# Attention block on eight cores: other warm-up products on TensorE, and three moves in the order of work

**Profiler page.** The page is one execution under the profiler, slowest core; times in us unless marked ns, Lnnn a source line. Parts: engine busy times, 40 slices in busy tenths (PEclk is TensorE's granted clock), DMA queues, the critical chain, the costliest instruction groups (busy, mean ns, idle before and its releaser), DMA issues.

```text
span 221.5 us, 3336 instructions; the slowest of 8 cores (217.7 to 221.5 us)
## 1 busy us (share of the span) xinstructions
PE 208.2 (94%) x1226; PEld 110.0 (50%) x1226; DVE 171.2 (77%) x218; ACT 165.8 (75%) x182; POOL 58.0 (26%) x30
## 2 busy tenths in 40 slices
PE   2899999999999999999999999999999999889991
PEld 2677857554334544555655455554554333245340
DVE  2685544995899889993999399958996599699662
ACT  2267696998798979896888699884779599676800
POOL 8518662402500260008000530017000800250000
PEclk9999999998899999999999999889999999999999
DMA  6926440333300032331000033330031000000112
GB/s 169 310 95 229 183 161 3 142 144 145 142 1 3 0 142 98 142 141 53 0 4 0 8 139 142 144 145 0 0 98 75 20 3 0 1 0 0 41 57 95
DMA packets 10260, 18.12 MB, mean 82 GB/s; under 512 B 1280, under 2 KB 2304, under 8 KB 10240
## 3 DMA queue, kind: packets, MB, share of 16 engines
q1 hardware_dynamic: 9808, 17.33, 22.2%
q10 hardware_dynamic: 432, 0.53, 0.7%
HBM read 3.18 MB, written 2.10 MB: 24 GB/s over the span
## 4 chain that ended last, share of the span: by engine, by line
PE 68%; DVE 14%; ACT 8%; issue 4%; DMA 2%; SPq 1%; POOL 0%; DVEq 0%; ACTq 0%; POOLq 0%
PE st L984 22%; PE po L997 20%; PE pj L825 9%; ACT probs L545 7%; PE pj L924 6%; DVE acc_v L758 4%; PE pj L890 3%; DMA xs<-x 2%; PE st L924 2%; PE po L924 1%; DVE scaled L602 1%; PE pj L1056 1%; DVE scratch L676 1%; PE po L890 1%; DVE scratch L681 1%
## 5 line engine op out<-in xcount | busy, mean ns | idle before, releaser
L545 ACT ACTIVATE probs<-st,neg_bound 128x1024 f32<-128x1024 f32 x124 | 131.9, 1116 | 28.8 <-PE st L984 26.8
L758 DVE TENSOR_TENSOR acc_v<-acc_v,probs 128x2048 f32<-128x2048 f32 x35 | 80.0, 2287 | 2.6 <-ACT probs L545 0.9
L984 PE MATMUL st<-qs,ks 128*128 128x512 f32 x244 | 76.3, 428 | 0.5 <-ACT probs L545 0.3
L439 POOL TENSOR_TENSOR acc_g<-probs 128x1024 f32<-128x1024 f32 x16 | 38.1, 2400 | 122.0 <-ACT probs L545 106.1
L997 PE MATMUL po<-probs,v 128*32 128x512 f32 x512 | 65.1, 614 | 0.0
L984 PEld LDWEIGHTS st<-qs,ks 128*128 128x128 f32 x244 | 41.3, 192 | 41.0 <-ACT probs L545 28.8
L997 PEld LDWEIGHTS po<-probs,v 128*32 128x32 f32 x512 | 12.7, 110 | 29.7 <-issue 28.3
L758 DVE TENSOR_TENSOR acc_v<-acc_g,probs 128x2048 f32<-128x2048 f32 x8 | 18.3, 2284 | 2.9 <-POOL acc_g L439 2.9
L712 DVE SCALAR_TENSOR_TENSOR part_l<-pj,vec,part_h 128x512 fp32r<-128x512 f32 x12 | 9.0, 747 | 10.4 <-ACT part_h L458 10.4
L676 DVE STREAM_TRANSPOSE scratch<-pj 128x512 f32<-128x512 f32 x7 | 5.0, 712 | 9.7 <-PE pj L890 9.7
L1005 PE MATMUL st<-group_mean 128*128 128x128 f32 x26 | 7.6, 455 | 5.2 <-DMA xs<-x 4.9
(11 more groups left out here) (147 smaller groups left out, 207.3 us busy)
## 6 DMA issues: line engine op xcount, KB each, us to landing
qs<-part_h SPq DMA_DIRECT2D x16, 256.0 KB, 2.5
ks<-part_h SPq DMA_DIRECT2D x12, 256.0 KB, 2.5
qs<-part_l SPq DMA_DIRECT2D x8, 256.0 KB, 2.5
ks<-part_l SPq DMA_DIRECT2D x6, 256.0 KB, 2.5
out<-xs SPq DMA_DIRECT2D x3, 512.0 KB, 4.0
xs<-x SPq DMA_DIRECT2D x1, 1024.0 KB, 7.4
ks<-oh SPq DMA_DIRECT2D x4, 256.0 KB, 2.7
xs<-x SPq DMA_DIRECT2D x2, 256.0 KB, 4.3
```

What stands on the lines that cost most here:

```text
L439: nc.gpsimd.tensor_tensor(acc_g[:, hs, :], probs[:, (T - 1) % RING, hs, :], probs[:, T % RING, hs, :], ALU.add).then_inc(added_g, 1)
L545: nc.scalar.activation(probs[:, T % RING, 2 * h:2 * h + 2, :], score_pairs[pair_of_scores(2 * T + h)], ACT.Exp, bias=neg_bound[:, g:g + 1] ...
L758: nc.vector.tensor_tensor(acc_v[:, :, :], before[:, :, :], probs[:, T % RING, :, :], ALU.add).then_inc(added_v, 1)
L984: ins = nc.tensor.matmul(score_pairs[pair_of_scores(k)][:, j, :], ks[:, g, 2 * e + j, P * m:P * m + P], qs[:, g, 2 * e + j, HALF * h:HALF ...
```

**Starting point.**

| what | value |
|---|---|
| time, median of 3 runs | 221.4 us (221.25 to 221.56) |
| the profiled execution: its own time | 223.27 us |
| its span on the slowest core (core 1) | 221.5 us |
| spans of the 8 cores | 217.7 to 221.5 us |
| mean granted TensorE clock, core 0, 1, 3 | 0.966, 0.974, 0.984; the other cores 1.000 |
| PE, DVE, ACT, POOL busy | 94%, 77%, 75%, 26% |

**Computes.**

```python
# x: (16, 256, 32, 32) float32; C = 256, 8 heads of d = 32, 8 groups, N = 1024
xn = _group_norm(x, gn_scale, gn_bias).reshape(B, Cc, N)
q = jnp.einsum('oc,bcn->bon', wq, xn) + bq[None, :, None]      # k and v likewise
attn = jnp.einsum('bhcn,bhcm->bhnm', q, k) * (1.0 / jnp.sqrt(jnp.float32(d)))
attn = jax.nn.softmax(attn, axis=-1)
out = jnp.einsum('bhnm,bhcm->bhcn', attn, v).reshape(B, Cc, N)
out = jnp.einsum('oc,bcn->bon', wo, out) + bo[None, :, None]
return x + out.reshape(B, Cc, H, W)
```

**Patch.** The job lists move the norm of the last query part in the first body from step 12 to step 11. The addition of tile 18 on VectorE comes one step later, behind the drains of that step and ahead of the rest. In the last body the products with the values run singly in the pair of steps 26 and 27 (they ran in twos) and in twos at steps 30 and 31 (they ran singly). The warm-up products take zeros of VectorE's first memset in bf16, 128 x 128 against 256 columns, in the place of float32 128 x 128 against 128 columns. 36 of them start when the zeros are set, ahead of x; 6 follow the arrival of x; 3 the mean; 9 the variance; 4 and 5 the later waits (before: 4, 3, 1, 2, 1, 2).

```diff
-    (10, 7, ("norm", "k", 0, 1, 0)), (12, 7, ("norm", "q", 1, 1, 0)), (13, 7, ("bound", 1, 0)),
+    (10, 7, ("norm", "k", 0, 1, 0)), (11, 7, ("norm", "q", 1, 1, 0)), (13, 7, ("bound", 1, 0)),
...
+RUNS_OF_LAST_PAIRS = {(B - 1, STEPS - 6): True, (B - 1, STEPS - 2): False}
+LATE_TILES = (18,)
...
     def short(self, step):
         pair = step - step % 2
+        if (self.b, pair) in RUNS_OF_LAST_PAIRS:
+            return RUNS_OF_LAST_PAIRS[self.b, pair]
         return not any(j[0] in ("q", "k", "v", "out") for i in range(2) for _, j in self.at(pair + i))
...
         def _(dve):
+            nc.vector.memset(squares[:, 0, 0:HALF // 2], 0.0).then_inc(zeros_set, 1)
             nc.vector.memset(ones[:, :], 1.0).then_inc(constants, 1)
...
+                    if T - 2 in LATE_TILES:
+                        add(T - 2)
                     if s - 1 in DECISIONS[bd.b]:
...
-                    if s > 0 and (T - 1) % MB in vector_tiles((T - 1) // MB):
+                    if s > 0 and (T - 1) % MB in vector_tiles((T - 1) // MB) and T - 1 not in LATE_TILES:
                         add(T - 1)
...
             def warm_up(products):
                 for i in range(products):
-                    nc.tensor.matmul(st[0][:, 0, 0:P], group_mean[:, :], group_mean[:, :], start=True, stop=True)
+                    nc.tensor.matmul(st[0][:, 0, 0:HALF // 2], squares[:, 0, 0:P], squares[:, 0, 0:HALF // 2],
+                                     start=True, stop=True)
+            pe.wait_ge(zeros_set, 1)
+            warm_up(36)
+            pe.wait_ge(x_first[CT - 1][NH - 1], 16)
+            warm_up(6)
             pe.wait_ge(constants, 1 + P // D)
-            pe.wait_ge(x_first[0][0], 16)
-            warm_up(4)
-            pe.wait_ge(x_first[CT - 1][NH - 1], 16)
-            warm_up(3)
...
                 if job == ("mean",):
-                    warm_up(1)
+                    warm_up(3)
                 elif job == ("var",):
-                    warm_up(2)
+                    warm_up(9)
                     pe.wait_ge(rstd_ready, 1)
-                    warm_up(1)
+                    warm_up(4)
                     pe.wait_ge(offset_ready, 1)
-                    warm_up(2)
+                    warm_up(5)
```

More of the change, by code:

```diff
@@ L293, in attention_block @@
         constants, rows_set, gps_constants = sem("constants"), sem("rows_set"), sem("gps_constants")
+        zeros_set = sem("zeros_set")
         out_stored = sem("out_stored")
```

**After the run.** Run time went down by 0.56%.

| what | before | after |
|---|---|---|
| time, ratio to before | 221.4 us | 0.9944 (0.9926 to 0.9961), so about 220.2 us |
| median core of an execution, median over executions | 219.0 us | 216.95 us |
| slowest core of an execution, median over executions | 219.9 us | 218.65 us |
| profiled execution: own time; spans of the 8 cores | 223.27 us; 217.7 to 221.5 us | 219.44 us; 216.4 to 217.6 us |
| PE, DVE, ACT, POOL busy | 94%, 77%, 75%, 26% | 95%, 80%, 76%, 27% |

The kernel is 1.24 us faster, half of the 2.5 us forecast. The typical core gained 2.05 us. The time is that of the slowest core, and it gained 1.25.

What follows compares the result with a forecast made beforehand. TensorE was taken to bound the middle (94% busy), a chain from x's arrival to the projections the prologue. Start 1.3, first body 0.9 and end 0.3 sum to 2.5 us, so 218.9 us, between 217.8 and 220.7 us.

Steps and rivals of the forecast that it cites:

- the start: Prologue: projections begin at TensorE's full rate, ending ScalarE idle times of 0.66 and 0.88 us; 1.3 us counted.
- the 42 products: Prologue: warm-up products ahead of the mean, rate rising halfway, end near 7.7 us, before the mean's product at 8.80 us.
- two waits in the first body: First body: earlier norm removes the bound's product's 0.5 us wait, later addition the third projection's 0.6 us; 0.9 us counted.
- End: Last scores: paired value runs fill the gap, four products in 1.41 us needing about 0.9; 0.3 us counted.
- The way to the other side: Prologue: zeros don't raise the rate, 42 products delay the mean over 1 us; near 221.9 us; slower given 0.07.

**Why the gain was half of the forecast.**

**The main cause of the gain.** The new warm-up has TensorE at its full rate when the projections begin. By the medians of the profiled cores it brings the first exponential 1.5 us forward, counted from the statistics. The forecast for the start was 1.3 us: two idle times of ScalarE, 0.66 and 0.88 us, that end when the first projections run at full rate. The mechanism holds: a pair of 512-column products that took 1.05 us takes 0.63, and with the new warm-up but no products behind the mean and the variance (steps of the first norm, whose last is the offset), where all eight cores were back at half rate, the first exponential came no earlier than before (offset to first exponential 14.4 us by the median, 13.6 before, 12.37 with the change). That the size fits is in part luck: of the second idle time 0.42 us stayed, and 0.3 us came from the mean and the variance, whose products also run faster and which the forecast left out. The Trainium skill, "TensorE: Matmul & The Clock Gate", section "Part 1: The HAM clock gate (the "warmup" mystery)", says that the array runs at half rate by default and is let up to 2.4 GHz by sustained work. The traces agree: the granted clock is 1.0 through the rest of the prologue from 16.3 to 20.2 us on in the kernel before, by the core, and from 4.8 to 7.0 us on with 36 zero products ahead of x, falls aside. On the slowest core the 42 products ended at 8.81 us, 1.1 later than reckoned, since the rate rose at 7.0 us and not halfway through them and the last six waited for x until 7.94; that was still ahead of the mean at 10.07.

**The main cause of the shortfall, first part: the time is that of the slowest core, and I reckoned one core.** Every term of the sum was read from one core and taken as a gain of all. By medians over the executions, the median core gained 2.05 us (219.0 to 216.95), near the 2.5 forecast, while the time gained 1.24. Before, the slowest core was 0.9 us behind the median one; after, 1.9 us. In 7 of 10 executions it was a core with a mean clock of 0.992 or less, in the kernel before in 5 of 30. Two things make such a core. The second of the list below was seen with the new warm-up only, in 13 of 56 profiled cores with it and in none of the 16 with the old products and the 8 with none behind the mean. The first isn't new, but now it costs: two of eight cores of the kernel before fell back to half rate in the prologue, and from the offset to the first exponential one of them took 12.9 us and the other 14.4, against a median of 13.6, since the others weren't at full rate by then either.

- *TensorE falls back to half rate in the prologue.* On the cores that fell it had idled 0.2 to 1.4 us waiting for x and 1.1 to 1.3 us ahead of the mean; other cores with the like idle times kept the rate. In one profile of the changed kernel one of eight cores fell (3.4 us long, first exponential 0.24 us late), in a second one four of eight; two of these fell for 6.8 us, had the first exponential 1.1 and 1.6 us late and ended 2.4 to 3.0 us behind the cores of their die that kept the rate, about 1 us of it by later x. With the products behind the mean and the variance taken out all eight cores fell; with the waits filled none of 16 did.
- *An instruction packet gets among the transfers of K.* With the new warm-up one packet of the instruction queue runs at 19.8 to 22.9 us on some cores, while the SP queue stacks K; on the others it runs from 23.2 us on. The last two or three of 48 landings then come 0.7 to 2 us late, the first scores wait 1.4 to 2.0 us, and the rate may fall to half for 3.4 or 6.8 us more. The wait alone costs 0.5 to 0.9 us at the first exponential and about 0.65 later, a fall of 3.4 us behind it 1.5 us more and one of 6.8 us 2.9; with falls the slowest core came to 219.6 to 220.8 us. Seven of eight cores met the wait with 84 products of 256 columns, with 63 none to three of eight in four profiles, none with 42 of them (in a kernel back at half rate), and none with 30 or 41 products of 512 columns. That goes with the number of instructions; why the packet comes early on some cores only isn't shown.

The test: with 41 products of 512 columns that also fill the waits, both are gone, the slowest core is 0.4 us behind the median one, and the kernel takes 219.6 us, 0.9901 (0.9884 to 0.9918) of the kernel before (221.6 us beside it), with a median core no faster than the changed one's. So about 1 us of the missing gain (0.9944 against 0.9901) was lost on slowest cores. How it divides between the two isn't settled: wide products without the filling gave 0.9925 (0.9907 to 0.9942), which would put about 0.4 us on the packet and 0.5 on the falls, but the intervals of neighbours overlap. That single timed executions of the changed kernel lose time to the packet is inferred, as they leave only the cores' clocks; of its two profiles one shows the wait on one core, the other on none.

**The main cause of the shortfall, second part: 0.9 us for two waits in the first body, of which 0.1 to 0.2 was had.** I took away a wait of 0.5 us of the bound's product and one of 0.6 us of the third projection, and didn't ask what would wait next. Both did go where they stood. The exponentials were 0.9 us ahead at step 14 and only 0.2 at step 16, where TensorE waits 0.56 us for ScalarE, by then with four exponentials back to back; they were 1.06 us ahead at step 22 and level at step 24, and the projection of step 23 now waits 0.75 us for the same drain. At step 26 the gain since the first exponential was 0.12 us, with the three moves alone 0.07. With the late addition undone the stretch from first exponential to last store took 188.1 us, against 188.03 with it. All three moves alone gave 0.9992 (0.9980 to 1.0005), 0.2 us on both the median core and (188.65 to 188.42) the stretch behind the first exponential, the end included.

**End.** Forecast 0.3 us for the value products in twos in the last steps; the last scores did shorten from 1.41 to 1.19 us, and what reached the end was about 0.14 us.

**A gain I hadn't counted.** The new warm-up alone shortens the stretch behind the first exponential by 0.35 us (188.65 to 188.3), and all of it comes at one place, step 26 of the second body, where the exponentials go from 0.06 us behind to 0.30 ahead. Before, VectorE idled 0.48 us ahead of its last addition before that step, on all eight cores; in every kernel here with the new warm-up, however many products it has, it idles 0.10. By which link isn't shown.

**The balance.** Of the forecast 2.5 us, about 1 us went to slowest cores, 0.7 to 0.8 was not in the two waits and 0.15 not at the end, while the start brought 0.2 more and the uncounted gain 0.35. That leaves the 1.24 us within 0.1.

**What stays open.** The two halves of the change don't add up: the new warm-up alone gave 0.9998 (0.9978 to 1.0019), the three moves alone 0.9992, both together 0.9944 and, once more, 0.9942. On profiled cores without wait or fall the moves are worth 0.27 us on top of the new warm-up. Why the slowest core is at 220.0 us without them and at 218.65 and 218.1 with them isn't shown; the scatter of single executions, 218.8 to 221.7 us, is as large as the effect.

**The way to the other side** (the zeros don't raise the rate; 221.9 us) did not come: zeros in bf16 raised it on all eight cores.

**What to carry to other kernels.**

When a kernel's time is that of its slowest core, read every core's span and granted clock, and ask of a change not only what the typical core gains but what it lets happen on one in eight. Products that wake TensorE should go on through every later wait of the prologue, and here 41 wide ones did that without the wait that came with 84 narrow ones; look at the instruction queue when you add instructions. A wait taken out of a stretch bound by two engines in turn is worth what is left after the next wait: follow the exponentials step by step to the end before crediting it.

**What the runs showed of the hardware that I had not expected.**

**Fetching instructions can hold up transfers.** With one packet of the instruction queue, 1.45 us long, in a window of 3 us in which the kernel's own queue filled the DMA engines to 84%, K's transfers took 3.8 and 4.8 us from issue to landing; without one, 2.9 and 2.7. At the end the DMA share was 0.07, about one engine of 16. The Trainium skill, "Runtime: NRT & Kernel Launch", section "Instruction fetch mechanics", says that a sequencer fetches its next block by a DMA queue of its own while it executes, and that this cost is "mostly hidden". Here it wasn't on 13 of the profiled cores: TensorE stood 1.4 to 2.0 us. "DMA: Bandwidth & Descriptors", section "Why a DMA increments its semaphore by 16 and not by 1", in the Trainium skill too, has a transfer spread over up to 16 engines that finish on their own, with the semaphore full when all have landed. The trace agrees: 15 of the 16 landings of each of three transfers on time, the last of each 0.7 us apart, and the scores start 0.1 us after the last one.

**The rate can be lost again within a prologue, on single cores.** Where TensorE had idled 1.1 to 1.3 us ahead of the mean, and 0.2 to 1.4 us before that for x, the rate fell on one to four of eight cores, at 10.6 to 13.2 us; with nothing to fill the waits behind the mean as well, it fell on all eight. The falls lasted 3.4, 6.8 or 10.2 us. Ahead of a core's first clock record the profile shows the clock as 1.00, though the durations (1.05 us for a pair that later takes 0.63) are those of half rate: there the durations are to be read, not the clock.
